# Attention values of graphs 0 and 1 on GpSimd, with a new order of turns and banks

**Profiler page.** One profiled execution on the slowest core, in us unless ns is written; L12 is line 12 of the kernel. 1 busy time (PEld: TensorE's weight loads), 2 busy tenths in 40 slices (PEclk: granted clock), 3 DMA queues, 4 the chain that ended last, 5 costly groups with the idle time before them and its releaser, 6 DMA issues.

```text
span 107.5 us, 2449 instructions; the slowest of 8 cores (106.9 to 107.5 us)
## 1 busy us (share of the span) xinstructions
PE 101.8 (95%) x766; PEld 96.0 (89%) x766; DVE 82.9 (77%) x261; ACT 75.6 (70%) x213; POOL 46.9 (44%) x89
## 2 busy tenths in 40 slices
PE   7999899999999999999999999999979978999991
PEld 7997689999999999999999999997869867999990
DVE  0496497975789879797999898999987997894601
ACT  4445328788696896789777696899739997793420
POOL 4436999723818144105062543507867255220200
PEclk9999999999999999999999999999999999999999
DMA  2889200000000000000000000000000000001021
...
## 3 DMA queue, kind: packets, MB, share of 16 engines
...
...
## 4 chain that ended last, share of the span: by engine, by line
PE 70%; DVE 8%; DMA 6%; issue 5%; ACT 3%; POOL 3%; SPq 2%; DVEq 0%; POOLq 0%; ACTq 0%
PE psum L814 10%; PE psum L832 7%; PE psum L833 7%; PE psum L837 7%; PE psum L994 7%; DMA theta_raw<-theta 6%; PE psum L807 6%; PE psum L827 6%; PE psum L821 5%; PE psum L1101 3%; PE psum L1047 3%; ACT scores L719 2%; PE psum L1085 2%; PE psum L1094 2%; POOL rstd L367 1%
## 5 line engine op out<-in xcount | busy, mean ns | idle before, releaser
L386 POOL TENSOR_TENSOR state_lo<-state,state_hi 128x256 fp32r<-128x256 f32 x20 | 15.3, 772 | 31.1 <-ACT state_hi L691 30.9
L832 PE MATMUL psum<-m_hi,gate_hi 128*128 128x256 f32 x60 | 18.7, 312 | 0.0
L367 POOL TENSOR_TENSOR rstd<-var_eps,minus_half 128x2 f32<-128x2 f32 x16 | 12.2, 763 | 10.8 <-DVE var_eps L448 10.3
L837 PE MATMUL psum<-m_lo,gate_hi 128*128 128x256 f32 x60 | 16.8, 286 | 0.0
L833 PE MATMUL psum<-m_hi,gate_lo 128*128 128x256 f32 x60 | 16.7, 280 | 0.0
L704 ACT ACTIVATE r_gate<-psum,gate_b 128x256 f32<-128x256 f32 x20 | 9.5, 477 | 6.4 <-PE psum L837 6.4
L994 PE MATMUL psum<-rh,gate_u 128*128 128x256 f32 x40 | 11.9, 378 | 0.0
L832 PEld LDWEIGHTS psum<-m_hi,gate_hi 128*128 128x128 f32 x60 | 11.4, 189 | 0.1
L833 PEld LDWEIGHTS psum<-m_hi,gate_lo 128*128 128x128 f32 x60 | 11.4, 189 | 0.1
L837 PEld LDWEIGHTS psum<-m_lo,gate_hi 128*128 128x128 f32 x60 | 11.1, 188 | 0.1
L814 PE MATMUL psum<-adj_tr_hi,ht_hi 128*128 128x256 f32 x40 | 11.0, 299 | 0.0
...
## 6 DMA issues: line engine op xcount, KB each, us to landing
...
```

The lines of the kernel that those rows point to most:

```text
L367: pool.tensor_tensor(rstd[layer][g], var_eps[layer][g], minus_half[:], ALU.pow).then_inc(rstd_set[layer], 1)
L386: pool.tensor_tensor(state_lo[g], state[g], state_hi[g].bitcast(F32), ALU.subtract).then_inc(state_lo_set, 1)
L832: pe.matmul(out, gate_hi[:, which, :], v_hi, start=start, stop=False, skip_group_check=True)
L837: return pe.matmul(out, gate_hi[:, which, :], v_lo, start=False, stop=False, skip_group_check=True)
```

**Timings so far.**

| what | us |
|---|---|
| median of 3 runs | 109.61 (109.34 to 109.74) |
| the profiled execution, device time | 109.27 |
| its span, first to last instruction, slowest core | 107.5 |
| TensorE (PE) busy | 101.8 |
| VectorE (DVE) busy | 82.9 |
| ScalarE (ACT) busy | 75.6 |
| GpSimd (POOL) busy | 46.9 |

**Task.**

```python
h = relu(layernorm(x)); x = x + L0(h)   # Chebyshev hops with adj, Theta1, relu
h = relu(layernorm(x)); x = x + L1(h)   # gated recurrent graph network, 5 steps
h = relu(layernorm(x)); x = x + L2(h)   # attention:
    e = (h @ a_i)[:, :, None] + (h @ a_j)[:, None, :]
    e = (e - mean(e)) * rsqrt(var(e) + 1e-14) * adj + adj
    e = where(e >= 0, e, 0.2 * e)
    alpha = softmax(e, axis=1)
    L2 = sigmoid(einsum('bij,bjd->bid', alpha, h))
h = relu(layernorm(x)); x = x + L3(h)   # powers of adj times h, times weight_1
# x: (32, 256, 128) f32, adj: (256, 256) f32
```

**Patch.** Both `values` turns of graphs 0 and 1 leave VectorE's list; GpSimd gets two turns in their place, which compute the same product, max(y2, 0) times the inverse sum, and set a semaphore of their own. The attend turns wait for whichever engine made the values. Graphs 2 and 3 keep theirs on VectorE. All four lists of turns are in a new order, and most turns of TensorE take another PSUM bank; among the moves, the results of graphs 0 to 2 come after the last low part of layer 3 on VectorE. No matmul is added or removed. The lists are cut here to the parts from the end of the gated steps on.

```diff
 
 VECTOR = """
...
-    state:2.2 m_lo:3.1 lift:0.4 state:0.4 m_lo:1.3 rh:3.1 ht_lo:2.3 x2:0 stats2:0 rh:1.3 var_eps2:0 kept:3.1 m_lo:2.3
-    lift:3.1 state:3.1 rh:2.3 kept:1.3 ht_lo:3.2 lift:1.3 state:1.3 kept:2.3 lift:2.3 m_lo:3.2 spread:0 square:0
-    state:2.3 ht_lo:1.4 rh:3.2 variance:0 ht_lo:2.4 m_lo:1.4 kept:3.2 lift:3.2 shift:0 state:3.2 rh:1.4 scores_t0:0
-    m_lo:2.4 scores_t1:0 kept:1.4 ht_lo:3.3 lift:1.4 peak:0 state:1.4 nbias:0 rh:2.4 m_lo:3.3 x2:1 inv_t0:0 stats2:1
-    kept:2.4 var_eps2:1 lift:2.4 state:2.4 rh:3.3 values_t0:0 x2:2 inv_t1:0 stats2:2 values_t1:0 var_eps2:2 kept:3.3
-    lift:3.3 state:3.3 spread:1 square:1 x3:0 ht_lo:3.4 variance:1 stats3:0 var_eps3:0 shift:1 m_lo:3.4 scores_t0:1
-    rh:3.4 scores_t1:1 spread:2 h3_lo:0 peak:1 square:2 nbias:1 kept:3.4 lift:3.4 variance:2 inv_t0:1 x1_kept:3
-    values_t0:1 x2:3 shift:2 stats2:3 inv_t1:1 var_eps2:3 values_t1:1 scores_t0:2 scores_t1:2 norm2_dve:3 peak:2 x3:1
-    nbias:2 stats3:1 var_eps3:1 inv_t0:2 values_t0:2 spread:3 square:3 inv_t1:2 values_t1:2 variance:3 h3_lo:1 shift:3
-    x3:2 stats3:2 scores_t0:3 var_eps3:2 peak_t0:3 nbias_t0:3 scores_t1:3 peak_t1:3 norm3_dve:2 inv_t0:3 nbias_t1:3
-    values_t0:3 result:0 h3_lo:2 inv_t1:3 values_t1:3 x3:3 stats3:3 var_eps3:3 norm3_dve:3 result:1 h3_lo:3 result:2
-    result:3.1 result:3.0
+    h0_lo:1 bias_lo stats0:3 norm0:2 x1:0 stats1:0 norm0:3 h0_lo:2 x1:1 stats1:1 norm1:0 ht_lo:0.0 x1:2 gate_lo stats1:2
...
+    lift:0.4 m_lo:3.1 state:0.4 ht_lo:2.3 x2:0 stats2:0 rh:3.1 var_eps2:0 m_lo:1.3 m_lo:2.3 kept:3.1 rh:1.3 lift:3.1
+    state:3.1 rh:2.3 kept:1.3 lift:1.3 ht_lo:3.2 state:1.3 spread:0 m_lo:3.2 square:0 ht_lo:1.4 kept:2.3 variance:0
+    lift:2.3 state:2.3 rh:3.2 shift:0 m_lo:1.4 kept:3.2 ht_lo:2.4 lift:3.2 state:3.2 rh:1.4 scores_t0:0 scores_t1:0
+    m_lo:2.4 kept:1.4 ht_lo:3.3 lift:1.4 state:1.4 rh:2.4 m_lo:3.3 x2:1 stats2:1 peak:0 var_eps2:1 kept:2.4 lift:2.4
+    nbias:0 state:2.4 rh:3.3 inv_t0:0 x2:2 inv_t1:0 stats2:2 var_eps2:2 kept:3.3 lift:3.3 state:3.3 spread:1 square:1
+    x3:0 ht_lo:3.4 variance:1 stats3:0 var_eps3:0 shift:1 m_lo:3.4 scores_t0:1 rh:3.4 spread:2 scores_t1:1 peak:1
+    square:2 nbias:1 kept:3.4 variance:2 lift:3.4 h3_lo:0 x1_kept:3 inv_t0:1 shift:2 x2:3 inv_t1:1 stats2:3 var_eps2:3
+    scores_t1:2 scores_t0:2 norm2_dve:3 peak:2 x3:1 nbias:2 stats3:1 var_eps3:1 inv_t0:2 values_t0:2 spread:3 inv_t1:2
+    square:3 values_t1:2 variance:3 h3_lo:1 shift:3 x3:2 stats3:2 var_eps3:2 scores_t0:3 scores_t1:3 peak_t0:3 peak_t1:3
+    nbias_t0:3 norm3_dve:2 nbias_t1:3 inv_t0:3 values_t0:3 h3_lo:2 inv_t1:3 values_t1:3 x3:3 stats3:3 var_eps3:3
+    norm3_dve:3 h3_lo:3 result:2 result:1 result:0 result:3.1 result:3.0
 """
 SCALAR = """
...
-    z_gate:2.4 cand:2.4 minus_mean2:1 leaky_t1:0 r_gate:3.3 weights_t1:0 z_gate:3.3 cand:3.3 h2:1 minus_mean2:2 tanh:0
-    state_hi:3.4 ht_hi:3.4 minus_mean3:0 m_hi:3.4 h2:2 raised_t0:1 raised_t1:1 r_gate:3.4 h3_hi:0 leaky_t0:1 z_gate:3.4
-    cand:3.4 weights_t0:1 h3_turned:0 leaky_t1:1 weights_t1:1 raised_t0:2 raised_t1:2 hops3:0 leaky_t0:2 tanh:1
-    leaky_t1:2 h2:3 weights_t0:2 minus_mean3:1 weights_t1:2 q:0 h3_hi:1 tanh:2 h3_turned:1 raised_t0:3 raised_t1:3
-    leaky_t0:3 hops3:1 weights_t0:3 leaky_t1:3 h3_hi:2 weights_t1:3 h3_turned:2 hops3:2 tanh:3 q:1 q:2 h3_hi:3
...
+    cand:2.4 r_gate:3.3 minus_mean2:1 weights_t0:0 weights_t1:0 z_gate:3.3 cand:3.3 h2:1 minus_mean2:2 tanh:0
+    state_hi:3.4 ht_hi:3.4 m_hi:3.4 h2:2 minus_mean3:0 raised_t0:1 r_gate:3.4 raised_t1:1 leaky_t0:1 h3_hi:0 z_gate:3.4
+    cand:3.4 leaky_t1:1 weights_t0:1 weights_t1:1 h3_turned:0 raised_t0:2 raised_t1:2 hops3:0 tanh:1 leaky_t0:2
+    leaky_t1:2 h2:3 weights_t0:2 minus_mean3:1 weights_t1:2 h3_hi:1 tanh:2 h3_turned:1 q:0 raised_t0:3 raised_t1:3
+    hops3:1 leaky_t0:3 leaky_t1:3 weights_t0:3 h3_hi:2 weights_t1:3 h3_turned:2 q:1 hops3:2 tanh:3 q:2 h3_hi:3
     h3_turned:3 hops3:3 q:3
 """
 TENSOR = """
...
-    w5:2.3@5 w34:2.3 turn2:0@4 u5:2.3 adj:3.2@0 adj_low:3.2 u3:3.2@3 turn:1.4@7 column:0@2 w4:3.2 w5:3.2@0 w4_low:3.2
-    adj:1.4@4 turn:2.4@5 var:0@6 adj_low:1.4 w34:3.2 u5:3.2 u3:1.4@2 w4:1.4 w4_low:1.4 row:0@3 adj:2.4@6 adj_low:2.4
-    w34:1.4 turn:3.3@0 w5:1.4@4 u5:1.4 u3:2.4@5 w4:2.4 w4_low:2.4 adj:3.3@7 adj_low:3.3 w5:2.4@1 back:1@3 w34:2.4 u5:2.4
-    u3:3.3@3 w4:3.3 w4_low:3.3 w5:3.3@4 back:2@2 w34:3.3 u5:3.3 turn2:1@7 attend_t0:0@5 attend_t1:0 column:1@0
-    turn:3.4@7 var:1@2 adj:3.4@4 adj_low:3.4 turn2:2@6 row:1@5 u3:3.4@2 w4:3.4 w4_low:3.4 w5:3.4@7 column:2@3 w34:3.4
-    u5:3.4 turn3:0@4 row:2@3 var:2@0 back_kept:3@7 back:3@2 hop3:0@0 hop3_low:0 attend_t0:1@1 out3:0@2 attend_t1:1
-    turn2:3@7 out3_hops:0 column:3@5 attend_t0:2@3 var:3@4 attend_t1:2 row:3@1 turn3:1@0 out3_c:0 hop3:1@0 hop3_low:1
-    out3:1@7 out3_hops:1 turn3:2@0 attend_t0:3@3 hop3:2@6 hop3_low:2 attend_t1:3 out3:2@0 out3_hops:2 out3_c:1 out3_c:2
-    turn3:3@5 hop3:3@3 hop3_low:3 out3:3.1@5 q3:3@1 q3_hops:3 out3:3.0@2 out3_hops:3 out3_c:3.1 out3_c:3.0
...
+    turn:3.2@4 w34:2.3 turn2:0@7 u5:2.3 adj:3.2@5 adj_low:3.2 column:0@7 turn:1.4@0 u3:3.2@6 w4:3.2 w4_low:3.2 w5:3.2@5
+    var:0@3 adj:1.4@4 adj_low:1.4 w34:3.2 u3:1.4@7 turn:2.4@3 u5:3.2 w4:1.4 w4_low:1.4 row:0@0 adj:2.4@4 adj_low:2.4
+    w34:1.4 w5:1.4@1 turn:3.3@5 u5:1.4 u3:2.4@2 w4:2.4 w4_low:2.4 adj:3.3@0 adj_low:3.3 w5:2.4@6 back:1@3 w34:2.4 u5:2.4
+    u3:3.3@7 w4:3.3 w4_low:3.3 w5:3.3@5 w34:3.3 back:2@1 u5:3.3 turn2:1@0 attend_t0:0@4 attend_t1:0 column:1@6
+    turn:3.4@5 row:1@0 var:1@7 adj:3.4@1 adj_low:3.4 turn2:2@4 u3:3.4@7 w4:3.4 w4_low:3.4 w5:3.4@2 column:2@6 w34:3.4
+    u5:3.4 var:2@3 turn3:0@5 back_kept:3@1 row:2@4 back:3@7 hop3:0@1 attend_t0:1@6 hop3_low:0 attend_t1:1 out3:0@2
+    turn2:3@6 out3_hops:0 column:3@5 attend_t0:2@1 var:3@6 attend_t1:2 turn3:1@5 row:3@0 hop3:1@7 hop3_low:1 out3:1@1
+    out3_c:0 out3_hops:1 turn3:2@4 hop3:2@0 attend_t0:3@6 hop3_low:2 attend_t1:3 out3:2@4 out3_hops:2 out3_c:1 out3_c:2
+    turn3:3@7 hop3:3@5 hop3_low:3 q3:3@3 out3:3.1@7 q3_hops:3 out3:3.0@4 out3_hops:3 out3_c:3.1 out3_c:3.0
 """
 POOL = """
     var_eps0:0 rstd0:0 var_eps0:1 rstd0:1 pick cheb0 var_eps0:2 var_eps0:3 rstd0:2 rstd0:3 adj2_sum var_eps1:0 rstd1:0
-    gate_sums var_eps1:1 rstd1:1 state_lo:0.0 var_eps1:2 rstd1:2 state_lo:1.0 state_lo:0.1 state_lo:2.0 weights3
-    state_lo:1.1 state_lo:0.2 var_eps1:3 rstd1:3 state_lo:2.1 state_lo:3.0 state_lo:0.3 state_lo:1.2 state_lo:2.2
-    state_lo:0.4 state_lo:1.3 state_lo:3.1 state_lo:2.3 rstd2:0 norm2:0 state_lo:3.2 state_lo:1.4 state_lo:2.4 x2_half:0
-    rs:0 state_lo:3.3 x2_half:1 rstd2:1 norm2:1 x2_half:2 rstd2:2 norm2:2 state_lo:3.4 rs:1 rstd3:0 norm3:0 rs:2
-    x2_half:3 rstd2:3 rstd3:1 norm3:1 rs:3 rstd3:2 rstd3:3
+    gate_sums var_eps1:1 rstd1:1 state_lo:0.0 var_eps1:2 rstd1:2 state_lo:1.0 state_lo:2.0 state_lo:0.1 state_lo:0.2
+    state_lo:1.1 var_eps1:3 rstd1:3 weights3 state_lo:2.1 state_lo:3.0 state_lo:0.3 state_lo:1.2 state_lo:2.2
+    state_lo:0.4 state_lo:3.1 state_lo:1.3 state_lo:2.3 rstd2:0 norm2:0 state_lo:3.2 x2_half:0 state_lo:1.4 rs:0
+    state_lo:2.4 state_lo:3.3 rstd2:1 norm2:1 values_pool_t0:0 values_pool_t1:0 rstd2:2 norm2:2 state_lo:3.4 rs:1
+    rstd3:0 norm3:0 rs:2 x2_half:2 values_pool_t0:1 x2_half:1 values_pool_t1:1 rstd2:3 rstd3:1 norm3:1 rs:3 rstd3:2
+    x2_half:3 rstd3:3
 """
 
 
@@ -226,6 +226,7 @@
             "back_kept_sum x1_kept_set back_sum x2_set x2_half_set turned2 h2_set column_sum spread_set square_set row_sum var_sum")
         score_var_set, score_rs_set, shift_set, att_sum, tanh_set, x3_set = sems(
             "score_var_set score_rs_set shift_set att_sum tanh_set x3_set")
+        values_pool_set = [sem(f"values_pool_set{t}") for t in range(NT)]
         raised_set, scores_set, leaky_set, weights_set, inv_set, values_set = (
             [sem(f"{n}{t}") for t in range(NT)] for n in ("raised_set", "scores_set", "leaky_set", "weights_set", "inv_set", "values_set"))
         peak_set, nbias_set = sems("peak_set nbias_set")
@@ -390,13 +391,19 @@
                     pool.wait_ge(x2_set, at("x2", g))
                     pool.tensor_scalar(x2_half[g], x2[g], 1.0, 0.5, ALU.mult, ALU.add).then_inc(x2_half_set, 1)
 
+                def values_of(t):
+                    def step(g, k):
+                        pool.wait_ge(inv_set[t], at(f"inv_t{t}", g))
+                        pool.tensor_scalar(tiles(values[g], t), tiles(y2[g], t), 0.0, inv[g][:, t:t + 1], ALU.max, ALU.mult).then_inc(values_pool_set[t], 1)
+                    return step
+
                 def rs_step(g, k):
                     pool.wait_ge(score_var_set, at("variance", g))
                     pool.wait_ge(consts_set, 1)
                     pool.tensor_tensor(score_rs[g], score_var[g], minus_half[:, 0:1], ALU.pow).then_inc(score_rs_set, 1)
 
                 steps = {
```

(71 more changed lines are left out.)

**Effect.** New time over old: 1.015, so slower.

| | before | after |
|---|---|---|
| median of 4 runs, us | 109.47 | 111.31 |
| range, us | 109.24 to 109.74 | 111.16 to 111.92 |
| ratio after / before | | 1.015 (95% interval 1.0118 to 1.0182) |
| span of the slowest core, us | 107.5 | 109.5 |
| VectorE busy, us | 82.9 | 83.6 |

The kernel became 1.8 us slower. No core stood out (spans of 108.7 to 109.5 us) and the granted clock was 1.0 on seven cores and 0.998 on the eighth, so neither a single core nor the clock explains the loss. The diff above is cut short at the attend turn: its last part is

What follows compares the result with a forecast made beforehand. The prediction took TensorE as the bound, with VectorE close behind. It summed -0.7 us of TensorE idle time, +0.3 us of queue delay and nothing in the tail to -0.4 us: 109.2 us from 109.61 us, range 108.1 to 110.4 us.

Steps and rivals of the forecast that it cites:

- The price of a values instruction on GpSimd: From 72 to 92 us: four instructions of 0.31 us on VectorE take 0.47 us each on GpSimd, 1.9 us more.
- The gain on VectorE: From 72 to 92 us: VectorE loses 1.2 us of work, so some 0.7 us of TensorE's idle 2.0 us goes.
- The queue on GpSimd: Ahead of graph 3's rstd: the queue grows by 1.35 us, idle time absorbs most, the delay is 0.3 us.
- The strongest slower case: At graph 3's rstd: 1.0 of 1.35 us becomes TensorE idle time, only 0.2 us gained elsewhere, giving 110.4 us.
- The upper bound from TensorE's gaps: From 72 to 92 us: TensorE is busy 18.01 of 20 us, so at most 2.0 us can be given back.
- The term for the tail: After 92 us: TensorE has no gap and the moved results leave the last stores in place, so nothing changes.

**Why the prediction was wrong.**

The prediction was 109.2 us, 0.4 us less than the 109.61 us that it started from; the kernel took 111.31 us, 1.5% more than the 109.47 us of the kernel before beside it.

**The main cause.** The attention values of graphs 0 and 1 are slow on GpSimd. TensorE waits for them, and they stand ahead of other work on GpSimd that TensorE needs too. Each is one instruction on 128x128 elements, max(y2, 0) times the inverse sum. It took 0.31 us on VectorE and 0.71 to 1.12 us on GpSimd. With these four instructions back on VectorE, and everything else as in the changed kernel, the time was 109.61 us: 1.7 us less, the whole loss. With only these four moved, and everything else as in the old kernel, it was 111.10 us, 1.3 us more than the old one beside it. With the operation max replaced by a multiplication by 1.0, which leaves out the relu, and all four still on GpSimd, they fell to 0.37 us each and the time to 109.88 us. So 1.4 of the 1.7 us hang on the operation max alone.

**The price of a values instruction on GpSimd: the step that failed.** The prediction took 0.47 us from the nearest instruction of the same shape, the subtract-and-multiply of the layer norm. The four took 0.88 us on average on the slowest core, 3.5 us in place of 1.9 us. The shape was the same, the operation was not, and the operation decided: 0.37 us with two multiplications, at least 0.71 us with max and a multiplication, in either order (the kernel took 111.29 us with max as the second operation). The Trainium skill, GPSIMD Engine Reference, section 4.1 (Engine selection), says that elementwise add, multiply or max with one input is roughly line-rate on GpSimd. By that rule max would have cost what the multiplication costs. In these runs the multiplication, at 0.37 us, came near VectorE's 0.31 us, and max, at 0.71 us, took 1.9 times as long as the multiplication.

**The gain on VectorE: wrong too.** The prediction counted on 0.7 us of TensorE's idle time to go, because VectorE gave up 1.2 us of work and its turns were put in a better order. VectorE did get free (16.33 us busy from 72 to 92 us, where it was 17.57 us), but the move brought no net gain at any price that was measured. Even with the 0.37 us form on GpSimd, cheaper than the 0.47 us foreseen, the kernel took 109.88 us, while the same order with the values on VectorE took 109.61 us. So even with a low price there was no gain over the kernel before (ratio 1.0024, interval 0.9998 to 1.0051), where 0.4 us had been forecast. VectorE was 88% busy in that stretch, and that share did not say that its work set the end. The new order of turns was good for about 0.2 us by itself (ratio 0.9983, interval 0.9969 to 0.9996). How much VectorE's relief gave before the queue took it back is not shown.

**The queue on GpSimd: right at graph 3, missed at graph 2.** The prediction said that GpSimd works in order, that the values stand ahead of the rstd of graph 3, and that 0.3 us of this would come through. It looked only at that rstd, which stands behind graph 1's pair, and that pair did cost little: with it alone on GpSimd the kernel took 110.01 us, 0.4 us more than with all four on VectorE. That is near the 0.3 us foreseen, in part by luck, as each of the two instructions took 0.71 or 0.72 us there. The same delay stood at graph 2, unseen: the values of graph 0 took 1.82 us as a pair, right ahead of the rstd and norm of graph 2, and this pair, on GpSimd beside graph 1's, cost a further 1.3 us, its direct waits included. When GpSimd executed its four instructions into a tile that nobody reads, with the values made on VectorE, the kernel still took 110.79 us, 1.2 us more than without them. The strongest slower case in the prediction let 1.0 us of this come through and ended at 110.4 us; it had the mechanism, but at about half the price per instruction, and only at graph 3.

**The direct wait: not in the sum.** The prediction had no term for the attend turns of TensorE waiting for the values themselves. TensorE idled 1.2 us in all for them, in four waits of at most 0.4 us. With the work of GpSimd kept as spare work, and the values that TensorE reads made on VectorE, the time was 110.79 us in place of 111.3 us, so the waits are worth about 0.5 us of the loss (an estimate, as VectorE had 1.2 us more to do in that kernel).

**The upper bound from TensorE's gaps** (at most 2.0 us can be given back) was never tested: the best of these kernels gained 0.2 us. It said nothing of the risk: the busy time of TensorE from 72 to 92 us changed by 0.18 us only, while eleven matmuls fell out of the stretch. The term for the tail, nothing, was right: the kernel trailed by 2.2 us at the attend turns of graph 2 and by 2.05 us at TensorE's last turn.

What stays open in part is the time above 0.71 us. It goes with what VectorE executes beside it. In the changed kernel the second values instruction of graph 1 took 0.97 us on four cores and 0.71 us on the other four, and where it was short, the instruction on VectorE that began 0.05 us behind it (an update of the scores, both inputs in SBUF) was long:

```profile
core 1 of [0, 1, 2, 3, 4, 5, 6, 7], span 109.5 us
88.34 0.97 POOL L397 TENSOR_SCALAR values<-y,inv 128x128 f32<-128x128 f32 x1
88.39 0.42 DVE L556 CUSTOM_DVE_ANT_0 scores<-scores,adj_tr 128x256 f32<-128x256 f32 x1
core 0 of [0, 1, 2, 3, 4, 5, 6, 7], span 109.3 us
88.26 0.71 POOL L397 TENSOR_SCALAR values<-y,inv 128x128 f32<-128x128 f32 x1
88.32 0.59 DVE L556 CUSTOM_DVE_ANT_0 scores<-scores,adj_tr 128x256 f32<-128x256 f32 x1
```

All eight cores show one picture or the other, so one of the two instructions pays for the overlap. The Trainium skill, SBUF — State Buffer, section "Who interferes with whom", says that a VectorE instruction with two SBUF inputs contends with a GpSimd instruction that reads SBUF, and that the lock is exclusive. These two pictures agree with it. Graph 0 fits less well: the second values instruction took 1.10 to 1.12 us on all cores. On core 1 it ran from 77.56 to 78.66 us, and beside it VectorE ran three instructions with both inputs in SBUF, almost without a pause (kept from 77.41 us, then lifted and state up to 78.63 us), none of them longer than 0.43 us. If GpSimd had waited only for the first of them, to 77.84 us, it would have been done at 78.55 us, and by that rule lifted would have had to wait, which it did not (0.42 us). No run here took the VectorE instructions away, so how this 0.4 us arises is not shown.
